# First attention by pairs of heads in the two 64-row halves of the array

## What was changed

The value stage and the one-head attention of layer 1 are replaced by one stage whose unit is a pair of heads in one batch: 16 units of twelve steps. The two heads lie in rows 0 to 63 and 64 to 127; each term of the scores and each trial product is two matmuls of 64 rows, one for each head, into two banks. The scores have four such terms, the last of which brings in the maxima, which PE and VectorE now spread without a DMA. There is one buffer of two banks for the scores and one for the trials, where there were rings of three. The values of a pair are projected as an item of the unit before. The masks on PE go: VectorE adds one while it takes the maxima, and multiplies diagonal tiles after the exponential. ScalarE and GpSimd handle both heads in one instruction. In the FFN, ScalarE computes magnitudes that VectorE computed, and VectorE takes the block maxima by absolute value. The other attentions keep the old stage.

```diff
+def stage_attend_pairs(c, tag, scale, w_qk, w_v, w_out):
+    nc, W = c.nc, 64
+    PAIRS = HEADS // 2
+    KT, HT = SEQ // P, GRP // P
+    steps = [(half, t) for half in range(2) for t in range((half + 1) * HT)]
+    NS, H0 = len(steps), HT
+    LAG, E_RING = 3, 4
+    diagonal = [st for st, (half, t) in enumerate(steps) if t >= half * HT]
+    items = [("project", "q"), ("project", "k"),
+             ("max", (0, 0), (1, 0)), ("max", (2, 0)), ("max", (3, 0)), ("turn", 0),
+             ("max", (4, 0)), ("max", (5, 0)), ("max", (6, 0)), ("max", (7, 0)), ("values",),
+             ("max", (4, 1), (5, 1)), ("max", (6, 1)), ("max", (7, 1)), ("turn", 1)]
+    NI = len(items)
+    splits = [n for n, (kind, *_) in enumerate(items) if kind in ("project", "values")]
+    turn_at = [items.index(("turn", half)) for half in range(2)]
+    first_in = {0: 0, 1: 1, 4: 5, 7: 10, 11: 14}
+    amid = {2: 2, 3: 4, 4: 6, 5: 7, 6: 9, 8: 11, 9: 12}
+    at_end = {2: 3, 5: 8, 9: 13}
+    pieces = [(0, 0, (0, 1, 2)), (1, 1, (3, 4, 5)), (1, 1, (6, 7))]
+    NP = len(pieces)
+    own_piece, late_piece = {8: 0}, {4: 1, 6: 2}
+    own_copy, late_copy = H0 + LAG, LAG
...
+        e = [s.sb(f"{tag}_e{i}", [P, 2, GRP]) for i in range(E_RING)]
+        e_hi, e_lo = ([s.sb(f"{tag}_e_{n}{i}", [P, 2, GRP], F32R) for i in range(E_RING)] for n in ("hi", "lo"))
...
+        ps, pm = s.ps(f"{tag}_ps", [P, 2, GRP]), s.ps(f"{tag}_pm", [P, 2, GRP])
+        po = [s.ps(f"{tag}_po{half}", [P, 2, GRP]) for half in range(2)]
...
+            with pool.Fori(0, PAIRS) as i:
+                for b in range(2):
+                    for n in range(NS):
+                        lo, slot = first_query(n), n % E_RING
+                        pool.wait_ge(e_rounded, (2 * i + b) * NS + n + 1)
+                        nc.gpsimd.tensor_tensor(e_lo[slot][:, :, lo:], e[slot][:, :, lo:], e_hi[slot][:, :, lo:].bitcast(F32),
+                                                ALU.subtract).then_inc(e_split, 1)
...
+            def item(i, b, n):
+                u = 2 * i + b
+                kind, *of = items[n]
+                if n == 0 and b == 0:
+                    pe.wait_ge(w_in, 16 * (i + 1))
+                pe.wait_ge(trial_read, 1 + u * NI + n)
+                if kind == "project":
+                    at = 0 if of[0] == "q" else 2 * W
+                    for part in range(2):
+                        first = b * SEQ + part * GRP
+                        ins = nc.tensor.matmul(pm[:, part, :], w[:, at:at + 2 * W], c.xnT[:, first:first + GRP], start=True, stop=True)
+                elif kind == "values":
+                    for t in range(KT):
+                        first = b * SEQ + t * P
+                        ins = nc.tensor.matmul(pm[:, t // HT, t % HT * P:(t % HT + 1) * P], c.xnT[:, first:first + P],
+                                               wv[:, bass.ds(i * P, P)], start=True, stop=True)
+                elif kind == "max":
+                    for t, _, lo, hi, at in parts_of(n):
+                        for g in range(2):
+                            ins = nc.tensor.matmul(pm[:, g, at:at + hi - lo], q_hi[b][head_rows(g), t * P:(t + 1) * P],
+                                                   k_hi[b][head_rows(g), lo:hi], start=True, stop=True)
+                else:
+                    most = neg_max[of[0]][:, :, :].rearrange("p g n -> p (g n)")
+                    ins = nc.tensor.matmul(pm[0:W + HT, 0, 0:P], most[:, 0:W + HT], c.ident[:, :], start=True, stop=True)
+                ins.then_inc(trial, 1)
...
+            def score(i, b, n):
+                u = 2 * i + b
+                half, t = steps[n]
+                if n in (0, H0):
+                    pe.wait_ge(trial_read, 1 + u * NI + turn_at[half] + 1)
+                pe.wait_ge(exp_done, 1 + u * NS + n)
+                lo, keys = first_query(n), slice(t * P, (t + 1) * P)
+                queries = slice(half * GRP + lo, (half + 1) * GRP)
+                for g in range(2):
+                    nc.tensor.matmul(ps[:, g, lo:], k_hi[b][head_rows(g), keys], q_hi[b][head_rows(g), queries], start=True, stop=False)
+                for g in range(2):
+                    nc.tensor.matmul(ps[:, g, lo:], k_lo[b][head_rows(g), keys], q_hi[b][head_rows(g), queries], start=False, stop=False)
+                for g in range(2):
+                    nc.tensor.matmul(ps[:, g, lo:], k_hi[b][head_rows(g), keys], q_lo[b][head_rows(g), queries], start=False, stop=False)
+                for g in range(2):
+                    ins = nc.tensor.matmul(ps[:, g, lo:], ones[head_rows(g), :], shift[b][head_rows(g), half, lo:], start=False, stop=True)
+                ins.then_inc(scored, 1)
+            def weigh(i, b, st):
+                u = 2 * i + b
+                half, t = steps[st]
+                if st in (0, H0):
+                    pe.wait_ge(bank_read[half], u * reads_of(half) + 1)
+                pe.wait_ge(e_split, u * NS + st + 1)
+                lo, slot = first_query(st), st % E_RING
+                for lhs, rhs in ((v_hi, e_hi), (v_lo, e_hi), (v_hi, e_lo)):
+                    for g in range(2):
+                        ins = nc.tensor.matmul(po[half][0:W + 1, g, lo:], lhs[b][:, t, g, :], rhs[slot][:, g, lo:],
+                                               start=st in (0, H0) and lhs is v_hi and rhs is e_hi,
+                                               stop=st in (H0 - 1, NS - 1) and rhs is e_lo, skip_group_check=True)
+                ins.then_inc(weighed, 1)
...
+            def unit(i, b, before, after):
+                for n in range(NS):
+                    if after and n in first_in:
+                        item(*after, first_in[n])
+                    for piece in pieces_at((i, b), before, n):
+                        put_out(*piece)
+                    score(i, b, n)
+                    if after and n in amid:
+                        item(*after, amid[n])
+                    if n >= LAG:
+                        weigh(i, b, n - LAG)
+                    elif before:
+                        weigh(*before, NS - LAG + n)
+                    if after and n in at_end:
+                        item(*after, at_end[n])
...
+            def round_e(i, b, n):
+                u, lo, slot = 2 * i + b, first_query(n), n % E_RING
+                if n in diagonal:
+                    act.wait_ge(masked, u * len(diagonal) + diagonal.index(n) + 1)
+                else:
+                    act.wait_ge(exp_done, 1 + u * NS + n + 1)
+                nc.scalar.activation(e_hi[slot][:, :, lo:], e[slot][:, :, lo:], ACT.Copy).then_inc(e_rounded, 1)
+            def unit(i, b, before, after):
+                u = 2 * i + b
+                for n in range(NS):
+                    if n == own_copy:
+                        copy_out(i, b, 0)
+                    if before and n == late_copy:
+                        copy_out(*before, 1)
+                    if after and n in first_in and first_in[n] in splits:
+                        split(*after, first_in[n])
+                    act.wait_ge(weighed, u * NS + n + 1)
+                    act.wait_ge(scored, u * NS + n + 1)
+                    lo, slot = first_query(n), n % E_RING
+                    nc.scalar.activation(e[slot][:, :, lo:], ps[:, :, lo:], ACT.Exp, scale=scale).then_inc(exp_done, 1)
+                    if n:
+                        round_e(i, b, n - 1)
+                    elif before:
+                        round_e(*before, NS - 1)
...
+                    dve.wait_ge(trial, u * NI + n + 1)
+                    nc.vector.memset(mark[:, 10 + n:11 + n], 0.0)
+                    for t, part, lo, hi, at in parts_of(n):
+                        row = t % HT
+                        if hi < (t + 1) * P:
+                            ins = nc.vector.tensor_reduce(out=neg_max_left[:, :, row], in_=pm[:, :, 0:hi - lo], op=ALU.max, axis=AX.X, negate=True)
+                            continue
+                        for g in range(2):
+                            ins = nc.vector.tensor_tensor_reduce(
+                                out=unused[:, g, at:at + hi - lo], in0=pm[:, g, at:at + hi - lo], in1=above[:, GRP - (hi - lo):], scale=-1.0,
+                                scalar=neg_max_left[:, g, row:row + 1] if part else -MASKED, op0=ALU.add, op1=ALU.min,
+                                accum_out=neg_max[t // HT][:, g, row:row + 1])
...
+            def mask(i, b, n):
+                u, lo, slot = 2 * i + b, first_query(n), n % E_RING
+                dve.wait_ge(exp_done, 1 + u * NS + n + 1)
+                here = e[slot][:, :, lo:lo + P]
+                nc.vector.scalar_tensor_tensor(out=here, in0=here, scalar=-MASKED, in1=keep[:, :].unsqueeze(1).to_broadcast([P, 2, P]),
+                                               op0=ALU.min, op1=ALU.mult).then_inc(masked, 1)
...
-def fp4_round(nc, link, src, sign, wait_sign, mag, level, above, stat, dst):
```

(176 more changed lines are left out.)

61 lines of the change are left out of this document (40 added, 21 removed).

## What the kernel has to compute

```python
q = split_heads(x @ Wq)          # 16 heads of 64
k = split_heads(x @ Wk)
v = split_heads(x @ Wv)
scores = jnp.einsum('bhqd,bhkd->bhqk', q, k) * scale
causal_mask = jnp.arange(t)[None, :] > jnp.arange(t)[:, None]
scores = jnp.where(causal_mask, -jnp.inf, scores)
attn = jax.nn.softmax(scores, axis=-1)
o = jnp.einsum('bhqk,bhkd->bhqd', attn, v)
...
return o @ Wo
...
# FFN, for x, w_gate, w_up, h and w_down:
scale = jnp.max(jnp.abs(xb), axis=-1, keepdims=True) / 6.0
idx = jnp.searchsorted(_MID, jnp.abs(xn))
q = _GRID[idx] * jnp.sign(xn) * scale
```

## The kernel as it stood

| what | before |
| --- | --- |
| time, median of three runs (lowest, highest) | 2427.3 us (2422.11, 2429.37) |
| the profiled execution's own time | 2430.93 us |
| its span | 2429.1 us |
| mean granted TensorE clock | 0.913 of full speed |
| PE busy over the span | 2004.1 us (83%) |
| VectorE busy | 1641.7 us (68%) |
| ScalarE busy | 1212.2 us (50%) |
| GpSimd busy | 856.8 us (35%) |

### Its profile

The page is one execution under the profiler, slowest core; times in us unless marked ns, Lnnn a source line. Parts: engine busy times, 40 slices in busy tenths (PEclk is TensorE's granted clock), DMA queues, the critical chain, the costliest instruction groups (busy, mean ns, idle before and its releaser), DMA issues. The chain is left out here.

```text
span 2429.1 us, 40095 instructions
## 1 busy us (share of the span) xinstructions
PE 2004.1 (83%) x11262; PEld 1230.4 (51%) x11265; DVE 1641.7 (68%) x3280; ACT 1212.2 (50%) x2569; POOL 856.8 (35%) x723
## 2 busy tenths in 40 slices
PE   6799999639999999999953336999998579999898
PEld 3367776325666666666632223344436324443676
DVE  5879998525555555555558857676747657774798
ACT  1055555316666666666631112466665326666554
POOL 0356676116666666666530011000005200000575
PEclk9899999769999999999976666899999669999999
DMA  1066664350000000000000005001104321100564
GB/s 39 0 147 147 146 147 101 137 185 22 28 31 29 20 31 29 28 22 29 29 10 0 0 23 134 14 15 26 26 1 104 108 34 28 27 19 8 130 149 110
DMA packets 75637, 140.32 MB, mean 58 GB/s; under 512 B 11616, under 2 KB 41216, under 8 KB 68400
## 3 DMA queue, kind: packets, MB, share of 16 engines
q1 hardware_dynamic: 74848, 138.69, 22.8%
q10 hardware_dynamic: 720, 0.79, 0.1%
HBM read 107.65 MB, written 31.59 MB: 57 GB/s over the span
## 5 line engine op out<-in xcount | busy, mean ns | idle before, releaser
L1675 ACT ACTIVATE a_e_sb<-a_ps 128x512 f32<-128x512 f32 (+3 forms) x1168 | 532.8, 494 | 470.3 <-PE a_ps L1563 244.1
L1747 DVE TENSOR_REDUCE a_neg_max_sb<-a_pm 128x1 f32<-128x512 f32 (+3 forms) x1152 | 574.9, 551 | 126.1 <-PE a_pm L1524 71.0
L1469 POOL TENSOR_TENSOR a_e_lo_sb<-a_e_sb,a_e_hi_sb 128x512 fp32r<-128x512 f32 (+3 forms) x384 | 384.6, 1009 | 274.8 <-ACT a_e_hi_sb L1664 272.0
L1560 PE MATMUL a_ps<-a_q_sb,a_k_sb 97*128 97x512 bf16 (+11 forms) x1536 | 460.6, 347 | 5.7 <-ACT a_e_sb L1675 5.2
L1522 PE MATMUL a_pm<-a_k_sb,a_q_sb 96*128 96x512 bf16 (+7 forms) x1152 | 380.2, 364 | 35.4 <-DMA a_k_sb<-a_k_parts 22.4
L989 POOL TENSOR_TENSOR e_hidden_sb<-e_prod_sb,e_share_sb 128x512 f32<-128x512 f32 x224 | 336.9, 1524 | 158.2 <-DVE e_prod_sb L953 134.6
L1560 PEld LDWEIGHTS a_ps<-a_q_sb,a_k_sb 97*128 97x128 bf16 (+2 forms) x1536 | 204.9, 144 | 164.5 <-ACT a_e_sb L1675 109.3
L962 DVE TENSOR_TENSOR e_hid_lo_sb<-e_hidden_sb,e_hid_hi_sb 128x512 fp32r<-128x512 f32 x224 | 268.3, 1200 | 0.2
L915 ACT ACTIVATE e_silu_sb<-e_pg 128x512 f32<-128x512 f32 x224 | 134.2, 599 | 198.4 <-PE e_pu L845 198.3
L1522 PEld LDWEIGHTS a_pm<-a_k_sb,a_q_sb 96*128 96x128 bf16 (+1 forms) x1152 | 147.7, 131 | 123.1 <-DVE a_neg_max_sb L1747 62.9
L1481 POOL COPY a_vv_sb<-a_v_sb 128x288 f32 (+1 forms) x16 | 7.2, 456 | 549.4 <-PE a_po L1591 480.1
(11 more groups left out here) (302 smaller groups left out, 3378.1 us busy)
## 6 DMA issues: line engine op xcount, KB each, us to landing
e_share_sb<-e_shares SPq DMA_DIRECT2D x112, 512.0 KB, 6.3
a_v_rows<-a_v_hi_sb SPq DMA_DIRECT2D x2, 4160.0 KB, 18.9
a_v_low_rows<-a_v_lo_sb SPq DMA_DIRECT2D x2, 4160.0 KB, 28.0
a_vv_sb<-a_v_rows SPq DMA_DIRECT2D x32, 260.0 KB, 2.7
a_vlo_sb<-a_v_low_rows SPq DMA_DIRECT2D x32, 260.0 KB, 2.9
e_gu_sb<-in_e_w SPq DMA_DIRECT2D x56, 128.0 KB, 5.3
a_q_parts<-a_q_part_sb SPq DMA_DIRECT2D x24, 256.0 KB, 3.4
a_q_sb<-a_q_parts SPq DMA_DIRECT2D x64, 96.0 KB, 2.8
```

Of the source, the lines that this page charges most:

```text
L1469: nc.gpsimd.tensor_tensor(e_lo[n % E_RING][:, lo:], e[n % E_RING][:, 0, lo:], e_hi[n % E_RING][:, lo:].bitcast(F32), ALU.subtract).then_in ...
L1560: ins = nc.tensor.matmul(bank[:, lo - first:], k[b][0:terms[m], m, g, t * P:(t + 1) * P], q[b][0:terms[m], m, half, g, lo - first:], start ...
L1675: nc.scalar.activation(e[st % E_RING][:, g, lo:], ps[n % RING][:, lo:], ACT.Exp, scale=scale).then_inc(exp_done, 1)
L1747: nc.vector.tensor_reduce(out=dst, in_=bank[:, 0:hi], op=ALU.max, axis=AX.X, negate=True).then_inc(trial_read, 1)
```

## Timing with the edit

Change in run time: -2.3%.

The changed kernel takes 2371.14 us (median of four runs, 2368.44 to 2374.7) against 2424.7 us before (four runs, 2421.61 to 2429.37): 53.6 us less, a ratio of 0.9774 with a 95% interval of 0.9759 to 0.979. The profiled execution took 2372.56 us, its span is 2371.0 us, its mean granted clock 0.904.

What follows compares the result with a forecast made beforehand. The prediction took the matrix engine (PE) to bound the kernel where the change acts, VectorE in the FFN. Value stage -55 us, pairs -48 and FFN -9 summed to -112 us: 2315 us, range 2230 to 2470.

Steps and rivals of the forecast that it cites:

- The price of the new start: Start of the first attention: preparing two heads through one trial buffer before scores can start gives back some 15 us.
- Value stage, -70 us and 15 back: Ahead of the first attention: the separate 70.4 us value stage goes, some 15 us come back, net -55 us.
- PE's own work, about -3 us a pair: Steady stretch of the first attention: PE's gains and losses net about -3 us a pair, -48 us over 16 pairs.
- a projection -4.2: Steady stretch: a pair loses one of two equal projections on PE, 4.2 us.
- masks -3: Steady stretch: a pair loses 32 mask matmuls on PE, at 0.1 to 0.23 us each, some 3 us or more.
- trials -2.5: Steady stretch: trial products of two heads overlap in the two halves of the array, saving some 2.5 us a pair.
- values +3.1: Steady stretch: a pair gains the value projection, 16 instructions paced by a 0.19 us weight load, 3.1 us.
- switching and score buffer +4: Steady stretch: half/whole array switching and one score buffer, each score waiting for the exponential before it, may cost 4 us a pair.
- the rival: Array halves or their weight loads run one after the other: some 12 us more per pair, about 2508 us; slower's chance 0.26.
- VectorE has room at 55 busy in 100: Steady stretch: VectorE gets masks and larger reads, but has room for them at 55 busy in 100.
- FFN, -9 us: FFN: VectorE, setting the pace, loses one operation in each of ten jobs, about 10 us; ScalarE's substitute mostly hides, -9 us.

## Looking back

### Why the prediction was right in its direction and twice too large

The kernel became 53.6 us faster, 2371.14 us after 2424.7, where 112 us were forecast. The main cause of the gain is that the separate value stage is gone; with the first unit's preparation it took 91.9 us up to the first score, and that stretch now takes 56.4 us. The FFN gave the second part. The steady stretch, from which 48 us were expected, gave 6.5 us with its end. These parts are read from one trace of each kernel; only the FFN's was undone in a run by itself.

Two steps of the forecast failed. The price of the new start was put at 15 us and came to 35. VectorE's masks and larger reads were put at nothing, though PE waits for them; of the 48 us expected from the sixteen pairs 6.5 came, and leaving the masks out alone made the kernel 28.4 us faster. (A pair is two heads in one batch. A trial product is a query-key product made one pair ahead, only so that VectorE can take its row maxima; PE writes all of them into one buffer. The mask is VectorE's multiplication of the diagonal tiles after the exponential.)

- **Value stage, -70 us and 15 back: the first half right, the second too small.** The stage of 70.4 us is gone, but the stretch up to the first score fell by 35.4 us, not 55. Preparing the first pair goes through one trial buffer, fifteen items one after the other, and there PE, VectorE and ScalarE add to 44.1 of 45.7 us at a granted clock of 0.54, near the 1.2 GHz level. The start takes 56.4 us where the old attention's took 21.5: 35 us came back, not 15. That the one buffer keeps the engines apart is read from this; no run gave the start a second one. With VectorE reading only 8 columns of each trial product, the first load to the first reload of weights took 50.5 us instead of 61.1.
- **PE's own work, about -3 us a pair: right in the net, not shown term by term.** The forecast's terms (a projection -4.2, masks -3, trials -2.5, values +3.1, switching and score buffer +4) add to -2.6, so to 42 us over sixteen pairs and not 48. With the masks on VectorE left out, which changes no instruction of PE, it was busy 38.8 us a pair at a clock of 0.99, against 41.2 us before the change at 1.00: -2.4. One projection instead of two saved 4.6 us a pair by its busy time (94.1 to 42.5 us in 500), and the value products added 2.2 us (24.6 in 500). The other terms were not measured one by one, so that the net agrees may in part be luck.
- **The halves of the array: the rival was wrong.** The rival said that the halves or their weight loads run one after the other. The two halves run side by side: score terms of 128 columns for both heads followed each other every 0.11 us while one weight load took 0.187. The Trainium skill, TensorEngine Tiling (Array Packing), section Tiling Modes, says that different tiles can execute weight loads and matmuls in parallel; the trace agrees, with these numbers.
- **"VectorE has room at 55 busy in 100": the step that failed in the pairs.** A share of busy time says nothing about when a result is wanted. PE's next trial product waits for VectorE to empty the only trial buffer, and a mask that stands ahead of that read delays it. With the masks left out the pair took 42.1 us instead of 44.4 and the kernel 28.4 us less; with only 8 columns of each trial product read, PE's work unchanged, the pair took 40.8 us and the kernel 62.9 us less (2308.29 us). In the changed kernel PE's idle time rose from 3.4 to 4.5 us a pair, all of it that has a releaser on VectorE, and the clock fell from 1.00 to 0.96; the same instructions lasted 39.9 us, where they lasted 38.8 without the masks at 0.99. So -2.4 us of instructions, +1.1 of clock (by this comparison) and +1.1 of waiting leave -0.2 us a pair: 44.4 us against 44.6.
- **What delays VectorE: GpSimd.** The median mask took 426 ns, but the mean was 669 and the longest 2654. With GpSimd's subtraction cut to 16 columns, and the programs of VectorE and PE unchanged, the longest mask took 517 ns, the pair 42.8 us and the kernel 2346.86 us, 24.3 us less. Leaving the masks out gave 28.4 us. With the masks of the scores back on PE the kernel took 2376.66 us: the place of the masks made no clear difference; by the length of the first attention they cost 33.1 us on PE and 35.3 on VectorE. The Trainium skill, SBUF — State Buffer, section SBUF: two separate sides, calls the port pair that VectorE and GpSimd share an exclusive lock, held for the whole instruction, which a VectorE operation with two SBUF inputs needs against a GpSimd one that reads SBUF. The mask has two such inputs, and the trace agrees: 1.47 us for a mask that started in the middle of a 2.4 us subtraction.
- **Switching and the single score buffer, +4 us a pair: the buffer that mattered was another.** In the steady stretch no idle time of PE was released by the exponential; the trial buffer was the one PE waited for. A longer gap at a change between half and whole array is seen: a score term of 512 columns behind whole-array work started at 740.90 us and the next one 0.34 us later, while the later ones follow each other after 0.23, and the whole-array product behind them started 0.34 us after the last. At 0.11 us a change and at least two changes in each of twelve steps that is, as an estimate, 2.6 us a pair or more. No run tested it.
- **FFN, -9 us: right.** With the FFN's magnitudes put back alone the kernel took 2380.52 us, 9.4 us more; by the ratios to the kernel before, about 11.

Two things stay open. Which waits of PE lower its clock is not settled: with the masks on PE its waits fell from 48.5 to 35.7 us in 500, and the clock stayed at 0.96. How the PE time of the per-unit value projection counts is not settled either: leaving out twelve of its sixteen instructions gave 14.8 us of some 25, with the clock down to 0.93.

### What to carry to other kernels

When work moves from the busiest engine to one with room by its share, look at what the busiest engine waits for next: here masks were put ahead of the reads that free PE's only trial buffer, PE paid for them in waiting, and its clock was lower than without them (0.96 against 0.99). Before giving VectorE an operation with both inputs in SBUF, look whether GpSimd runs long operations on SBUF at that time; compare the operation's median duration with its mean and its maximum. A stage that is removed gives back its length less what the next stage's start grows by: here 70.4 us less 35, where the start goes through one buffer and its engines worked one after the other.

### What the runs showed of the hardware

- A VectorE operation on 256 columns with both inputs in SBUF, the mask, took 406 ns at least and 2654 ns at most beside GpSimd's subtractions, and 517 ns at most with these cut to 16 columns. An operation with one input in PSUM, the output's addition, was not stretched there: at most 353 ns.
- Two products of 64 rows by 512 columns in the two halves started every 0.23 us together, and two of 128 columns every 0.11 us, with weight loads of 0.187 us hidden in both halves.
- A wait of PE can cost twice: after a stretch in which it was busy 0.83 us of 3, the granted clock was 0.56 and two 512-column weighing products took 1.11 us instead of 0.67.
- Less work on PE alone can lower its clock: with twelve value instructions a pair left out, the granted clock of the steady stretch went from 0.96 to 0.93, and the mean of the whole kernel was 0.896 to 0.902 in the four runs against 0.904 to 0.907.
